# Score rows of a graph network: from a TensorE broadcast to a trip through device memory

**Profile.** One profiled execution on the slowest core, in us unless ns is written; L12 is line 12 of the kernel. 1 busy time (PEld: TensorE's weight loads), 2 busy tenths in 40 slices (PEclk: granted clock), 3 DMA queues, 4 the chain that ended last, 5 costly groups with the idle time before them and its releaser, 6 DMA issues.

```text
span 2503.7 us, 48215 instructions
## 1 busy us (share of the span) xinstructions
PE 2399.7 (96%) x16007; PEld 1702.9 (68%) x16104; DVE 2022.2 (81%) x7199; ACT 2027.2 (81%) x4202; POOL 1681.0 (67%) x1610
## 2 busy tenths in 40 slices
PE   2699999999999999999999999999999999999995
PEld 2477767777677766777767776777767776677764
DVE  3777788878888788878887888887898878888867
ACT  2577788878887888888888888887888888888876
POOL 2355676667876678666776668666787667866674
PEclk8699999999999999999999999999999999999997
DMA  5111131213211222111321123211321122211121
GB/s 167 50 26 18 43 89 30 39 31 77 68 39 26 56 73 64 22 39 45 79 62 33 32 48 96 35 39 30 77 69 39 27 56 74 63 31 30 40 51 64
DMA packets 299274, 129.89 MB, mean 52 GB/s; under 512 B 210960, under 2 KB 297744, under 8 KB 299024
## 3 DMA queue, kind: packets, MB, share of 16 engines
q1 hardware_dynamic: 299024, 126.81, 21.3%
HBM read 59.66 MB, written 16.78 MB: 31 GB/s over the span
## 4 chain that ended last, share of the span: by engine, by line
PE 82%; DVE 6%; ACT 5%; POOL 4%; issue 2%; SPq 1%; DMA 1%; another core or an unknown queue 0%; DVEq 0%; POOLq 0%; ACTq 0%
PE psY L527 35%; PE psH L513 30%; PE psG L492 6%; PE psG L513 4%; PE psT L486 2%; PE psT L479 2%; PE psT L587 1%; PE psG L587 1%; ACT psH L693 1%; PE psH L463 1%; ACT rr L671 1%; ACT ghi L693 1%; ACT xs L671 1%; POOL rb L1214 1%; POOL xs L1191 1%
## 5 line engine op out<-in xcount | busy, mean ns | idle before, releaser
L527 PE MATMUL psY<-w2h,ghi 128*128 128x256 f16 x3072 | 837.4, 273 | 5.5 <-DVE rr L873 3.3
L527 PE MATMUL psY<-w2h,glo 128*128 128x256 f16 x3072 | 837.3, 273 | 0.0
L527 PE MATMUL psY<-w2l,ghi 128*128 128x256 f16 x3072 | 837.3, 273 | 0.0
L693 ACT ACTIVATE ghi<-psH,b1col 128x512 f16<-128x512 f32 x672 | 464.9, 692 | 308.3 <-PE psH L513 296.1
L863 DVE TENSOR_TENSOR glo<-psH,ghi 128x512 f16<-128x512 f32 x672 | 458.3, 683 | 253.2 <-ACT psH L693 252.9
L513 PE MATMUL psH<-hth,w1h 128*128 128x512 f16 x1344 | 509.8, 379 | 9.3 <-DMA htl<-nhl 5.8
L513 PE MATMUL psH<-htl,w1h 128*128 128x512 f16 x1344 | 509.9, 379 | 0.0
L513 PE MATMUL psH<-hth,w1l 128*128 128x512 f16 x1344 | 509.9, 379 | 0.0
L693 ACT ACTIVATE psH<-psH,b1col 128x512 f32<-128x512 f32 x672 | 446.4, 664 | 0.0
L527 PEld LDWEIGHTS psY<-w2h,ghi 128*128 128x128 f16 x3072 | 300.6, 98 | 101.2 <-DVE glo L863 7.3
L527 PEld LDWEIGHTS psY<-w2l,ghi 128*128 128x128 f16 x3072 | 300.6, 98 | 94.5
(11 more groups left out here) (176 smaller groups left out, 4708.3 us busy)
## 6 DMA issues: line engine op xcount, KB each, us to landing
xin<-in_x_dram SPq DMA_DIRECT2D x32, 512.0 KB, 3.8
x<-in_x_dram SPq DMA_DIRECT2D x32, 512.0 KB, 5.0
out_dram<-ob SPq DMA_DIRECT2D x30, 512.0 KB, 2.9
adjin<-in_adj_dram SPq DMA_DIRECT2D x33, 256.0 KB, 3.9
adj<-in_adj_dram SPq DMA_DIRECT2D x30, 256.0 KB, 3.3
glo<-in_L_gnn_W_dram SPq DMA_DIRECT2D x3, 1024.0 KB, 5.0
ghi<-in_L_gnn_W_dram SPq DMA_DIRECT2D x3, 1024.0 KB, 5.0
hth<-nhl SPq DMA_TRANSPOSE x96, 3.2
```

Source lines behind the costliest of these rows:

```text
L527: last = pe.matmul(psY[b // 2][:, b % 2 * D:(b % 2 + 1) * D], g[:, c, b * P:(b + 1) * P], w[:, l, c, :], start=(c == 0 and n == 0 and b % ...
L693: last = act.activation(dst, bank[:], ACT.Gelu, bias=b1col[:, layer(k), m:m + 1], scale=1.0 / WSCALE)
```

**Starting point.**

- median of 3 runs: 2504.99 us (2504.34 to 2505.41)
- the profiled execution: 2505.46 us, span 2503.7 us
- TensorE products: 2399.7 us, 96% of the span
- VectorE: 2022.2 us, 81%
- ScalarE: 2027.2 us, 81%
- GpSimd: 1681.0 us, 67%
- mean granted TensorE clock: 0.982

**Reference program.**

```
mask = adj + eye > 0
for l in range(3):
    si = x @ attn_w[l, :d];  sj = x @ attn_w[l, d:]
    scores = si[:, :, None] + sj[:, None, :] + attn_b[l]
    scores = where(scores >= 0, scores, 0.2 * scores)
    attn = softmax(where(mask, scores, -inf))
    h = layernorm(x + attn @ x) * g1 + beta1
    ff = gelu(h @ W1 + b1) @ W2 + b2
    x = layernorm(h + ff) * g2 + beta2
```

**Change tried.** The sj columns of a stage are written to device memory, 4 bytes per element, and read back as one row of 512 numbers into all 128 partitions of `vv`. GpSimd adds the mask, which is now kept as 0 or -2^100. ScalarE computes the kink from `vv` into `psT`, one gelu later than before; VectorE's sum with the maximum moves behind the normalisation, and the exponentials follow one gelu later too. In the phase of the second network that uses `psT` at step 3, that use moves to step 4. The second network's own scores stay on TensorE.

```diff
@@ SyncE: new, called first in window(it, k) for stage k + 2
+            def spread_scores(it, n):
+                h = n % 2
+                sp.wait_ge(score_cols, stage(it, n, 2, 1))
...
+                    sp.dma_start(rows_dram[h:h + 1, :].rearrange("a (b j) -> j (a b)", j=P),
+                                 scol[n % SLOTS][:, 0:GB]).then_inc(col_out, 16)
+                sp.wait_ge(col_out, stage(it, n, 16, 16))
+                if has(it, n - 1):
+                    sp.wait_ge(probs, stage(it, n, 1, 0))
+                apart(sp)
+                sp.dma_start(flat(vv[:]), rows_dram[h:h + 1, :].broadcast_to((P, T))).then_inc(row_in, 16)
@@ TensorE
-                    if step == 1 and has(it, k + 2):
...
-                        pe.wait_ge(score_cols, stage(it, k + 2, 2, 1))
-                        score_rows(scol[(k + 2) % SLOTS], mask0[(k + 2) % SLOTS], sj_ps)
-                    if step in (3, 5) and phase == 0 and has_group(it, q - 1):
+                    if step in (4, 5) and phase == 0 and has_group(it, q - 1):
@@ ScalarE
-                    if step == 1 and has(it, k + 2):
-                        act.wait_ge(sj_ps, stage(it, k + 2, 1, 1))
+                    if step == 2 and has(it, k + 2):
+                        act.wait_ge(row_ok, stage(it, k + 2, 1, 1))
                         act.wait_ge(kcol_ok, stage(it, k + 2, 1, 1))
-                        kink(rl, kcol).then_inc(kink_ok, 1)
-                    if step == 2 and has(it, k + 2):
...
+                        for b in range(GB):
+                            last = act.activation(psT[:, b * P:(b + 1) * P], vv[:, b, :], ACT.Relu,
+                                                  bias=kcol[:, b:b + 1], scale=KINK)
+                        last.then_inc(kink_ok, 1)
+                    if step == 3 and has(it, k + 2):
...
                         exps(e1, vv, nmax, rsum).then_inc(probs, 1)
-                    if step == 2 and l1 and phase == 2:
+                    if step == 3 and l1 and phase == 2:
                         act.wait_ge(l_max, group(it, q, 1, 1))
                         exps(le1, lv, lnmax, lrsum).then_inc(l_probs, 1)
                     if step == 2 and phase == 1 and has_group(it, q - 1):
...
-                    if step in (4, 6) and phase == 0 and has_group(it, q - 1):
+                    if step in (5, 6) and phase == 0 and has_group(it, q - 1):
@@ VectorE
-                                          .broadcast_to((P, GB, P)), ALU.is_le).then_inc(mask0_ok, 1)
+                                          .broadcast_to((P, GB, P)), ALU.is_le).then_inc(mask_raw, 1)
+                        dve.wait_ge(mask_raw, group(it, g, 1, 1))
+                        dve.tensor_scalar(mask0[g % SLOTS][:], mask0[g % SLOTS][:], -BIG, None,
+                                          ALU.mult).then_inc(mask0_ok, 1)
@@ VectorE, step 2: from ahead of the residual to behind the normalisation
-                        scores_and_max(rl, vv, nmax).then_inc(max_ok, 1)
+                        scores_and_max(vv, vv, nmax).then_inc(max_ok, 1)
@@ GpSimd
+                if has(it, k + 2):
+                    s = (k + 2) % SLOTS
+                    pool.wait_ge(row_in, stage(it, k + 2, 16, 16))
+                    if layer(k + 2) == 0:
+                        pool.wait_ge(mask0_ok, group(it, (k + 2) // PER * SLOTS + (k + 2) % PER, 1, 1))
+                    pool.tensor_tensor(vv[:], vv[:], mask0[s][:], ALU.add).then_inc(row_ok, 1)
```

More of the change, by code:

```diff
@@ L289, in graph_networks_kernel @@
         score_cols = sem("score_cols")
-        sj_ps = sem("sj_ps")
+        col_out = sem("col_out")
+        row_in = sem("row_in")
+        mask_raw = sem("mask_raw")
+        row_ok = sem("row_ok")
         kcol_ok = sem("kcol_ok")
@@ L335, in graph_networks_kernel @@
         late_out = sem("late_out")
+        rows_dram = nc.dram_tensor("score_rows", (2, T), F32).ap()
         x_dram = x.rearrange("(g b) n d -> n g b d", b=GB)
@@ L368, in load_edges @@
                 sp.dma_start(adjin[:], grp(adj_dram, it, s)).then_inc(adj_in, 16)
+            def spread_scores(it, n):
+                h = n % 2
+                sp.wait_ge(score_cols, stage(it, n, 2, 1))
+                if has(it, n - 1):
+                    sp.wait_ge(row_in, stage(it, n, 16, 0))
+                apart(sp)
+                with nc.allow_non_contiguous_dma(reason="a small column"):
+                    sp.dma_start(rows_dram[h:h + 1, :].rearrange("a (b j) -> j (a b)", j=P),
+                                 scol[n % SLOTS][:, 0:GB]).then_inc(col_out, 16)
+                sp.wait_ge(col_out, stage(it, n, 16, 16))
+                if has(it, n - 1):
+                    sp.wait_ge(probs, stage(it, n, 1, 0))
+                apart(sp)
+                sp.dma_start(flat(vv[:]), rows_dram[h:h + 1, :].broadcast_to((P, T))).then_inc(row_in, 16)
             def turn_n(it, k):
@@ L400, in window @@
                 begun = isinstance(it, int) and it == 0
+                if has(it, k + 2):
+                    spread_scores(it, k + 2)
                 if has(it, k + 4) and layer(k + 4) == 0 and not (begun and k + 4 == 0):
@@ L730, in window @@
                         norm(xs[g % SLOTS], xin, ln0, ACT.Relu).then_inc(relu_ok, 1)
-                    if step == 1 and has(it, k + 2):
-                        act.wait_ge(sj_ps, stage(it, k + 2, 1, 1))
+                    if step == 2 and has(it, k + 2):
+                        act.wait_ge(row_ok, stage(it, k + 2, 1, 1))
                         act.wait_ge(kcol_ok, stage(it, k + 2, 1, 1))
-                        kink(rl, kcol).then_inc(kink_ok, 1)
-                    if step == 2 and has(it, k + 2):
+                        if has(it, k + 1):
+                            act.wait_ge(pt_ok, stage(it, k + 1, 1, 1))
+                        if l1 and phase == 2:
+                            act.wait_ge(l_max, group(it, q, 1, 1))
+                        if phase == 0 and has_group(it, q - 1):
+                            act.wait_ge(l_pt_ok, group(it, q - 1, 1, 1))
+                        for b in range(GB):
[3 more added lines that the diff above has]
+                    if step == 3 and has(it, k + 2):
                         if has(it, k + 1):
@@ L956, in window @@
                         second_half(it, k, q, 0)
-                    if step == 2 and has(it, k + 2):
-                        dve.wait_ge(kink_ok, stage(it, k + 2, 1, 1))
-                        scores_and_max(rl, vv, nmax).then_inc(max_ok, 1)
                     if step == 2 and has(it, k - 1):
@@ L969, in window @@
                         last.then_inc(n_ok, 1)
+                    if step == 2 and has(it, k + 2):
+                        dve.wait_ge(kink_ok, stage(it, k + 2, 1, 1))
+                        scores_and_max(vv, vv, nmax).then_inc(max_ok, 1)
                     if step == 3 and has(it, k - 1):
```

**After the run.** The kernel now needs 37.8% more time.

The changed kernel takes 3451.61 us (median; 3449.68 to 3454.95), the kernel before 2505.19 us: a ratio of 1.378 (95% interval 1.3756 to 1.3804). That is 946 us more, or 9.9 us in each of the 96 stages, far outside the predicted range and on the other side.

What follows compares the result with a forecast made beforehand. The prediction took TensorE, busy 96% of the span, as the bound: 2505 us, less 62 for score rows taken off it, plus 32 for extra table loads, gave 2475 us, with a range from 2438 to 2522.

Steps and rivals of the forecast that it cites:

- TensorE bounds the kernel, and its score rows are 0.65 us per stage, 62 us: TensorE, busy 96%: dropping four transposes per stage, 0.65 us, saves 62 us over 96 stages; alone this gives 2443 us.
- Two transfers: Score row through device memory: 3.9 us each, landing near 1257; kink in time or up to about a microsecond late.
- the sum: Whole kernel: 2505 - 62 + 32 = 2475 us; the 32 is about 1 us per extra table-load pair in some 32 stages.
- The strongest other side: ScalarE's extra table loads reach TensorE whole: 2505 - 62 + 82 = 2525 us; slower was given 0.29.
- GpSimd's 1.2 us per stage fits into its waits: GpSimd's added work, an extra 1.2 us per stage, mostly fits into its waits; no term in the total.

**Why the prediction was wrong.**

The forecast was 2475 us and the kernel took 3451.61 us, against 2505.19 us before. The main cause is the write of the score columns to device memory in 512 pieces of 4 bytes: it took 8.56 us in the chain of a stage, and with the same bytes in 128 pieces of 16 the kernel took 2700.1 us, 751 us less. The second cause is the changed order of the lists, which cost more than the work taken off TensorE was worth. The steps, from changed to before:

| kernel | us | difference |
|---|---|---|
| the changed kernel | 3451.6 | |
| write in 16-byte pieces | 2700.1 | -751.5 |
| no write; the row read from the input x | 2642.9 | -57.2 |
| no transfer at all | 2639.2 | -3.7 |
| output exponential beside the score exponentials | 2605.3 | -33.9 |
| mask addition early in GpSimd's list | 2588.0 | -17.3 |
| order of before on ScalarE, VectorE and TensorE | 2465.7 | -122.3 |
| the kernel before | 2505.2 | |

The differences are those of this order of steps; taken in another order they could share out otherwise. From the run without the write down, the first network's scores lack sj. The step to it also shortens GpSimd's addition from 1.40 to 1.15 us.

- **TensorE bounds the kernel, and its score rows are 0.65 us per stage, 62 us.** Right in size: with the score rows off TensorE, no transfer, the mask addition on GpSimd and the other engines' lists in their old order, TensorE was busy for 2338.1 us in place of 2399.7, 61.6 us less. Only 39 us of it reached the end (2465.7 us). The other 22 us came back as idle time of TensorE: span less busy time is 125.6 us there and 104.0 us before.
- **Two transfers (a write to device memory and a read back into all partitions), each priced like a 256 KB load at 3.9 us, bring the rows in 7.8 us after the columns, and ScalarE's kink (its part of the leaky relu) starts in time or up to a microsecond late; the sum had no term for it.** This step failed. The read of 256 KB was near its price (5.0 us median, 6.03 us in the stage shown), but the write of 2 KB was given the time of a load with large pieces. It took 8.56 us in that stage and kept SyncE waiting 8.7 us on average. Both transfers took 14.6 us, and ScalarE, which works its list in order, stood 9.4 us per stage (904.5 us in all) before the kink while the gelus that TensorE needs stood behind it. On pieces like these, the Trainium skill's page "DMA: Bandwidth & Descriptors", in "Specifications", puts the least size for full rate at 512 bytes, with a read-modify-write below that. Both layouts are below it, and the traces still have 8.7 against 1.3 us. What decided here was the step from 4 to 16 bytes, or from 512 pieces to 128; the run changed both, and with them how far apart the pieces of a partition land, so which of these it was stays open.
- **The strongest other side was the extra table loads at full price, 2525 us.** That was not the danger. With the second network's output exponential put beside the scores' exponentials, and no transfer, the kernel took 33.9 us less, where the sum had 32. This agreement is partly luck: it was 27 pairs of loads and not 32, at 1.26 us each and not 1, in a kernel whose chain ran through ScalarE more than through TensorE.
- **GpSimd's 1.2 us per stage fits into its waits.** Open. Moving the addition to the head of GpSimd's list gave 17.3 us: ScalarE's wait for it fell from 118.8 to 13.2 us, but the wait for the layer norm's result `yb`, which now came behind the addition in that list, rose from 42.6 to 140.2 us. No run left the addition out. With the old order on the other engines and the addition in place, TensorE was idle only 22 us longer than before.
- **Not in the prediction: what the exponentials moved behind.** Their move by one gelu was counted only for its table loads. But ScalarE's list also holds the copy that waits for `yb`. In the old order the exponentials and a table load run while `yb` is being made; moved behind the copy, they leave ScalarE idle for it (140.2 us of waiting, 8.8 us with the old order) and then come on top. The old order as a whole gave back 122.3 us, twice what TensorE's part was worth, and ScalarE's idle time (span less busy time) fell by 115 us with it, from 550 to 435 us. That the exponentials are the main part is read from these waits; they were not moved back alone.

So the forecast would have missed its direction even with a quick trip: with no transfer at all, the changed order took 2639.2 us, 5.35% more than before.

The write could hardly have been priced from the kernel before. Its trace has loads in 4-byte pieces, at the start and beside other loads (issues, KB each, median us to landing):

```profile
b1raw<-in_L_gnn_b_dram SPq DMA_DIRECT2D x3, 4.0 KB, 7.4
g1col<-in_L_gnn_g_dram SPq DMA_DIRECT2D x3, 1.0 KB, 2.2
```

Those are 1024 and 256 pieces each. An estimate for 512 pieces, on the line between the two, is 3.9 us, the same as the prediction's price; the write took more than twice that. No write in such pieces stands in the trace of before.

**What to carry to other kernels.**

Price a transfer by a row of its own shape and direction, pieces first and bytes second; where the trace has none, treat the wait for it as unknown and put the consumer where a late arrival holds up nothing else. When a piece of work moves in the list of an in-order engine, look at each wait it moves behind: work that fills a wait can be free where it stands and cost up to its full length after it. Work taken off the bounding engine is worth at most its length while the lists that feed that engine stay as they are; here 62 us of it became 39 us even so.

**What the runs showed of the hardware beside this.**

TensorE's granted clock fell with its waits. The timeline of TensorE in the kernel after, around a wait for the gelu's low part:

```profile
1736.22 0.38 PE L535 MATMUL psG<-htl,w1h 128*128 128x512 f16 x1
1736.44 0.38 PE L535 MATMUL psG<-hth,w1l 128*128 128x512 f16 x1
1741.73 0.39 PE L549 MATMUL psY<-w2h,ghi 128*128 128x256 f16 x1 [4.92 <-DVE glo L885]
...
1744.26 0.63 PE L535 MATMUL psH<-hth,w1h 128*128 128x512 f16 x1
1744.69 0.63 PE L535 MATMUL psH<-htl,w1h 128*128 128x512 f16 x1
```

Ahead of 4.92 us without a product, products of 512 columns start 0.22 us apart; behind it 0.43 us, the lower of the two levels (1.2 and 2.4 GHz). The granted clock was 1.00 from 1720 to 1736 us and 0.50 from 1741.7 to 1744 us. The mean granted clock was 0.88 over the kernel after and 0.982 before, and 0.982 again with the 16-byte pieces. TensorE's busy time was 2607.2 us in place of 2375.2 us without the trip, for the same products. The 751 us of the write contain what of this reached the end; it was not tried separately, and TensorE is 8% of the chain of the kernel after.

VectorE's subtraction for the low part of `yb` became longer without any change to it: a median of 1.19 us before, 2.26 us in the run without the trip and with the exponentials together, up to 3.27 us. In that run VectorE's timeline has

```profile
1303.29 3.25 DVE L883 TENSOR_TENSOR nhl<-yb,nhl 128x1024 f16<-128x1024 f32 x1
```

and GpSimd's has

```profile
1303.09 2.36 POOL L1226 TENSOR_TENSOR rb<-yb,rows 128x1024 f32<-128x1024 f32 x1
```

GpSimd's operation started first and ended at 1305.45; VectorE's ended at 1306.54, 1.09 us later, as if it had waited for GpSimd's to end and then run at its own length. The Trainium skill, "SBUF — State Buffer", section "SBUF: two separate sides", describes a port pair that the two engines share by an exclusive lock, held for a whole instruction; by that rule, the trace agrees. What brought the two together more often was the mask addition's late place in GpSimd's list: with that addition at the head of the list and nothing else moved, the subtraction's median was 1.19 us again, and its mean 1.52 us in place of 2.00 us (1.26 us before).
